# An attention and feed-forward layer on one core: the softmax normalisers moved ahead of the mask, and one power moved by a step

## The diff under test

VectorE computes the normalisers of step kk-2 ahead of the mask of step kk-1, no longer behind the copy of the weights and the evacuation of the output. GpSimd's power for y stands ahead of the scaling of step 5 of a chunk, no longer ahead of that of step 6. No instruction is added or removed.

```diff
@@ VectorE, step(i, kk)
                 if full and st.p == WO_AT:
                     dve.wait_ge(misc_mm, misc_x(st.c + 1, 1))
                     normalise_x(st.c + 2)
+                ready = Step(i, kk - 2)
+                if reached(ready.k, 0) and (full or kk < 2):
+                    normalisers(ready)
                 if reached(masked_now.k, 0) and (full or kk == 0):
                     if kk == 1:
                         dve.wait_ge(edge_first, 16 * (i + 1))
...
                     dve.wait_ge(ot_hi, out.k + 1)
                     nc.vector.tensor_tensor(ot["lo"][:, out.p, :], ps_o[:, 0:CHUNK],
                                             ot["hi"][:, out.p, :].bitcast(F32), ALU.subtract).then_inc(ot_lo, 1)
-                ready = Step(i, kk - 2)
-                if reached(ready.k, 0) and (full or kk < 2):
-                    normalisers(ready)
                 if full:
                     dve.wait_ge(hi_done, qk_count(st.k + 1))
@@ GpSimd, step(i, kk)
                 st = Step(i, kk)
-                if st.p == 6 and reached(st.c, 1):
+                if st.p == 5 and reached(st.c, 1):
                     y_power(st.c - 1)
                 scale_weights(st)
                 if st.p == 7 and reached(st.c, 1):
```

## The program it belongs to

```python
def attention(x):                      # applied to layernorm(x)
    Q, K, V = x @ Wq + bq, x @ Wk + bk, x @ Wv + bv      # 16 heads x 64
    scores = einsum('bhid,bhjd->bhij', Q, K)
    columns = where(band, scores, 0.0)                    # outside the band: 0, not -inf
    attn = softmax(columns, axis=-1)                      # over all 2048 keys
    return (attn @ V) @ Wo + bo
x = x + layernorm(attention(layernorm(x)))
x = x + layernorm(ffn(layernorm(x)))                      # silu(x wg) * (x wu), then wd
```

## Where the time went without the edit

| | |
|---|---|
| Time, median of 3 runs | 1049.47 us (1049.46 to 1050.08) |
| Profiled execution: its own time, its span | 1051.73 us, 1049.9 us |
| Mean granted TensorE clock | 0.985 |
| Busy: TensorE, VectorE, ScalarE, GpSimd | 960.8, 760.4, 618.7, 418.6 us |
| Stretch 60 to 820 us (attention): TensorE busy | 710.0 of 760 us, granted clock 1.00 |
| Same stretch: VectorE waits for GpSimd's power ahead of normalising y | 28.2 us, 14 times, longest 2.0 us |

### Its profile

One profiled execution on the slowest core, in us unless ns is written; L12 is line 12 of the kernel. 1 busy time (PEld: TensorE's weight loads), 2 busy tenths in 40 slices (PEclk: granted clock), 3 DMA queues, 4 the chain that ended last, 5 costly groups with the idle time before them and its releaser, 6 DMA issues. The chain is left out here.

```text
span 1049.9 us, 26317 instructions
## 1 busy us (share of the span) xinstructions
PE 960.8 (92%) x8445; PEld 848.0 (81%) x8445; DVE 760.4 (72%) x3038; ACT 618.7 (59%) x1915; POOL 418.6 (40%) x788
## 2 busy tenths in 40 slices
PE   5899999998999899989998999899989997899996
PEld 3578989797979798979797989797878886789895
DVE  5676676866686767676867687778676866688885
ACT  4265665665666566666666666666666666465653
POOL 3333343433343434343434343435343433153535
PEclk9899999999999999999999999999999998899999
DMA  9000000000000000000000000000000011010101
GB/s 330 11 2 6 2 3 2 3 2 4 2 3 2 4 2 3 2 4 2 2 2 5 2 3 2 4 2 3 2 4 2 2 46 47 1 40 20 40 20 41
DMA packets 15380, 17.71 MB, mean 17 GB/s; under 512 B 2892, under 2 KB 14181, under 8 KB 15256
## 3 DMA queue, kind: packets, MB, share of 16 engines
q1 hardware_dynamic: 14552, 13.88, 4.0%
q10 hardware_dynamic: 704, 2.17, 0.5%
HBM read 11.74 MB, written 4.19 MB: 15 GB/s over the span
## 5 line engine op out<-in xcount | busy, mean ns | idle before, releaser
L1224 POOL TENSOR_SCALAR s<-s,neg_em,inv 128x256 f32<-128x256 f32 x512 | 277.7, 557 | 0.1
L867 ACT ACTIVATE s<-s,neg_m 128x256 f32<-128x256 f32 x512 | 252.9, 502 | 0.0
L1221 POOL TENSOR_TENSOR r<-em,inv 128x12 f32<-128x12 f32 x128 | 26.7, 208 | 504.6 <-DVE inv L1055 504.6
L1038 DVE CUSTOM_DVE_ANT_0 s<-ps_s,masks 128x256 f32<-128x256 f32 x512 | 186.1, 420 | 0.5
L858 ACT ACTIVATE q_hi<-ps_proj,bias_col 128x256 fp32r<-128x256 f32 x129 | 61.1, 474 | 181.9 <-PE ps_proj L575 181.9
L1111 DVE COPY pt<-ps_row 128x512 f32<-128x512 f32 x128 | 88.5, 692 | 79.2 <-PE ps_row L615 78.6
L670 PE MATMUL ps_row<-pt,v 128*64 128x128 f32 (+1 forms) x1536 | 140.3, 318 | 4.7 <-DVE ot_lo L1114 4.7
L615 PE MATMUL ps_pt<-ident,s 128*128 128x128 f32 x512 | 84.0, 287 | 46.5 <-POOL s L1224 32.5
L997 DVE SCALAR_TENSOR_TENSOR q_lo<-ps_proj,bias_col,q_hi 128x256 fp32r<-128x256 f32 x129 | 62.4, 484 | 86.5 <-ACT key_hi L858 86.5
L670 PEld LDWEIGHTS ps_row<-pt,v 128*64 128x64 f32 x1536 | 91.0, 137 | 40.6 <-issue 6.3
L615 PEld LDWEIGHTS ps_pt<-ident,s 128*128 128x128 f32 x512 | 55.0, 142 | 68.2 <-POOL s L1224 45.3
(11 more groups left out here) (264 smaller groups left out, 2589.5 us busy)
## 6 DMA issues: line engine op xcount, KB each, us to landing
x_res<-in_x SPq DMA_DIRECT2D x8, 512.0 KB, 10.3
out<-f_y SPq DMA_DIRECT2D x16, 256.0 KB, 2.1
raw_k<-in_wk ACTq DMA_DIRECT2D x1, 1024.0 KB, 8.0
raw_v<-in_wv SPq DMA_DIRECT2D x1, 1024.0 KB, 9.9
raw_q<-in_wq ACTq DMA_DIRECT2D x1, 1024.0 KB, 11.5
raw_o<-in_wo SPq DMA_DIRECT2D x1, 1024.0 KB, 10.6
f_int_gate<-in_w_gate SPq DMA_DIRECT2D x1, 768.0 KB, 5.0
f_int_up<-in_w_up SPq DMA_DIRECT2D x1, 768.0 KB, 6.8
```

Source lines behind the costliest of these rows:

```text
L867: last = nc.scalar.activation(s[:, slot, u, :], s[:, slot, u, :], ACT.Exp, bias=neg_m[:, slot, u:u + 1], accum_out=total[:, slot, u:u + 1])
L1038: nc.vector.tensor_tensor_reduce(out=s[:, slot, u, :], in0=ps_s[h][:, tile * WIN:(tile + 1) * WIN], in1=masks[:, MASK_AT[2 * st.cp + tile] ...
L1224: last = nc.gpsimd.tensor_scalar(s[:, slot, u, :], s[:, slot, u, :], neg_em[:, slot, u:u + 1], inv[:, slot, u:u + 1], ALU.add, ALU.mult)
```

## Timing with the edit

Run time went down by 3.2%.

| | before | after |
|---|---|---|
| Time, median | 1049.78 us (1049.46 to 1050.59, 4 runs) | 1016.47 us (1014.90 to 1017.73, 4 runs) |
| Ratio to before, 95% interval | | 0.9681 (0.9664 to 0.9698) |
| Profiled execution: time, span | 1051.73, 1049.9 us | 1014.90, 1013.1 us |
| Mean granted TensorE clock | 0.985 | 0.979 |
| Busy: TensorE, VectorE | 960.8, 760.4 us | 961.2, 781.6 us |

The kernel is 33.3 us (3.2%) faster by the medians. The two profiled executions lie 36.8 us apart, because that of before was its slowest and that of after its fastest; this matters when their stretches are added up.

The account below looks back on a forecast made before the run. TensorE was taken to bound attention, waiting for GpSimd's scaling: 30.0 + 3.7 = 33.7 us of waits, some 3 us more ahead and behind, less 4 us, about 33 us off 1049.5, so 1016.5 us, range 1009 to 1031.

Parts of the forecast that it names:

- What bounded the kernel: Attention stage: TensorE is the bound, waiting 30.0 us in 22 cases for GpSimd's scaling and 3.7 us for the mask.
- What made the normalisers late: Chunk ends: VectorE waits about 2 us for GpSimd's power behind a scaling, so masks late and gives normalisers later still.
- Which part does it: Earlier normalisers let scaling start some 1.8 us earlier; the power ahead of scaling 5 removes VectorE's 2 us wait.
- The price on VectorE: Ordinary step: VectorE waits for exponentials from 494.43 to 495.32, mask ends about 1.25 us later, 0.9 us remain before scores.
- The slower case: VectorE's new wait reaches TensorE with 0.4 us in each of 128 steps, ending near 1066 us; chance of slower 0.04.
- The term that was sized without its cause: TensorE, no place named: 4 us subtracted from the gain for waits left or new.
- The term ahead and behind: Stretches ahead of and behind the 60 to 820 us of attention: some 3 us more gained.

## Afterwards

### Why the prediction was right, and what it left out at the loop's return

It said 1016.5 us, and 1016.47 us were measured. The main cause is the one it named: TensorE waited for weights that GpSimd scaled too late, 30.0 us before the change and 0.2 us after it. Its story of what made the normalisers late was right only in part, and two small terms of its sum came out near for reasons it didn't have.

- **What bounded the kernel.** The prediction held that TensorE sets the time in attention and loses it by waiting for GpSimd's scaled weights, 30.0 us, and for the mask, 3.7 us, in the stretch from 60 to 820 us. This was right, and it is the main cause of the 33.3 us: with the change these waits are 0.2 us and nothing, TensorE's own work stayed (960.8 and 961.2 us busy), and steps that had no wait kept their length. With the attention loop written out as straight code, the old order has 33.3 us of waits for the scaling (60 to 800 us) and the new order 0.2 us, and they lie 40.5 us apart.
- **What made the normalisers late.** The prediction put it down to VectorE's wait of some 2 us a chunk for GpSimd's power. For the first of TensorE's two waits at a change of chunk this was wrong. With the power moved alone VectorE no longer waits for it, and yet the reciprocal stood 3.63 us into the step, as before (3.64; one step earlier 2.43), and TensorE's wait stayed (1.20 us where it was 1.15). The reciprocal is late there because VectorE masks that step 1.2 us later than an ordinary one, behind the statistics of y. VectorE's wait for the power came in part from the late normalisers, behind whose scaling the power stood, not the other way round: with the normalisers moved alone the power ended 0.77 us before it was needed, and that wait was gone too.
- **Which part does it.** The prediction gave each part its share: earlier normalisers let scaling begin earlier, and the earlier power frees VectorE from its wait. The first is enough. With the normalisers moved alone the kernel took 1019.18 us (ratio 0.9696, 0.9679 to 0.9712, beside 0.9681, 0.9664 to 0.9698, for both). With the power moved alone it took 1026.39 us (ratio 0.9761). The parts overlap: by the ratios they are worth 3.0% and 2.4% alone and 3.2% together.
- **The price on VectorE.** The prediction put the new wait for the exponentials at some 0.9 us in an ordinary step, and held that 0.9 us would remain between the mask and the scores, and that the idle time ahead of q_lo would take the delay up. All three were right: VectorE waits up to 0.9 us, 35.0 us in 60 waits; the mask ends 0.85 us before the scores; and q_lo's idle time fell from 76.3 to 41.3 us. With the normalisers directly behind the mask this wait is away and the kernel took 1018.11 us (0.9692, 0.9665 to 0.9719), no faster within 2.8 us. A second price was not foreseen: the negation of the row maxima right behind the mask now mostly runs while GpSimd scales, and its mean went from 171 to 373 ns; it too stayed inside the slack. The slower case that the prediction named, 0.4 us a step on TensorE, happened nowhere: the ordinary steps kept their 5.08 us. (On top of 1016.5 us, 128 such steps come to 1067.7 us, not the 1066 it gave.)
- **The term that was sized without its cause.** The prediction subtracted 4 us for waits left or new, and named no place for them. The place is the return of the attention loop (where it goes back to its start), six times. There 2.5 to 2.8 us of TensorE's waits went away at five returns (at that of 455 us 0.72 for the mask, 0.37 for an evacuation and 1.60 for the scaling) and 1.4 at the sixth (352 us), but the steps around them got only 0.8 to 1.2 us shorter. The first return alone shows 2.6, as a drop of the clock there had made a later step 7.00 us long before the change, 5.43 after it. TensorE's idle time at the return grew from 2.2 to 2.5 us to 2.6 to 3.0 us. Behind it the clock was at 0.50 for 3 us at all six returns, so that the next step took 6.80 to 6.94 us where the same step in straight code took 5.42. Before the change the clock was at 0.50 directly behind one return only (352 us), and there it was hidden: TensorE then waited for the scaling anyway, 1.38 us where it had been 1.60. With the passes written out the change is worth 40.5 us in place of 33.3, so some 7 us were handed back at the returns. In the stretch from 60 to 820 us of the profiled pair 28.8 us were won of the 33.7 that were added up. So 4.9 us stand against the 4: 5.7 us were missed at the returns, and 1.0 us more than their waits was won at the changes of chunk between.
- **The term ahead and behind.** Put at 3 us, it was 8.0 us in the profiled pair: 0.7 us up to the first transposes beside their wait, which the 30.0 hold already, 1.4 for a wait at 820.94 us, 3.3 in the last three steps, and 2.6 behind them, where the output projection's wait for an evacuation fell from 2.85 to 0.96 us. These terms add up to the 36.8 us between the profiled pair and not to the 33.3 between the medians. That the forecast came within 0.1 us is chance, as the runs of the changed kernel alone spread over 2.8 us.

Behind all six returns of the changed kernel the granted clock was 0.50, and it was 0.95 or more in the 3 us after that, with TensorE at work throughout. The Trainium skill, page "TensorE: Matmul & The Clock Gate", in the part "The HAM clock gate", has the array's clock at half rate as the default, released by activity. The traces agree. It says too that the point at which the clock changes varies from run to run. Each kernel has one trace here, so no run shows that; within one trace the kernel with the power moved alone had 0.50 behind a 2.72 us stop and 1.00 behind one of 2.64 us.

What stays open: what in a return stops the engines, why TensorE's idle time there grew by some 0.5 us, and why the clock was at 0.50 directly behind all six returns after the change and behind one before. In the changed kernel VectorE (436.2 us), ScalarE (436.4 us) and TensorE (435.7 us) end their pass within 0.7 us of each other, while before VectorE came 2.5 us after TensorE; that they disturb each other was not tested. That the running scaling is what lengthens the negation is read from when the two coincide; no run changed that alone.

### What to carry to other kernels

When a fast engine waits only at a few steps of a long pipeline, look one and two engines upstream for a small operation (here three of 0.2 us on four columns) that stands behind large ones, and weigh the wait it would bring ahead of them against the slack of that engine in the ordinary step: both are rows of the trace. Two moves that cure the same delay don't add up, so test each alone before keeping both. And once the waits inside a loop are gone, look at the loop's return: here writing them out took some 27 us off 1016.5. Last, a wait next to a delay need not be its cause: here moving the power took VectorE's wait away and left the normalisers as late as they were.

### What the runs showed of the hardware

- A return of the attention loop stops TensorE for 2.2 to 3.1 us with "issue" as the only releaser, and VectorE for 1.1 to 2.7 us; written out, no such stop is seen, and the kernel took 989.30 us in place of 1016.47.
- Behind such a stop the granted clock is sometimes at 0.50 and sometimes at 1.00, and the length of the stop does not decide it alone: in the kernel with the power alone 0.50 to 0.64 stood behind stops of 2.31 and 2.37 us, 1.00 behind stops of 2.53 and 2.64 us. With the drop, the step behind the stop took 1.3 to 2.8 us longer than the 5.42 us of straight code, in the kernels where it held no other wait.
- VectorE's negation of the row maxima, 128x4 elements, took 0.17 us in all 128 cases in which no scaling ran on GpSimd as it began (the kernel before), and 0.17 to 0.50 us, 0.375 on average, in the 127 cases in which one did (the changed kernel). The mask, on 128x256 elements out of PSUM, took 420 and 421 ns in the two.
